# Filling a block-diagonal operand with one VectorE product a tile, in place of eight ScalarE activations a chunk

## The diff under test

ScalarE's `fill_diag` and its calls go. VectorE gets one: after group 3 of each tile it multiplies x0 of the tile, broadcast over the eight rows, by the mask, broadcast over the 39 fields, and so writes the tile's 128 x 312 elements of `diag`, zeros included; the memset of `diag` at the start goes too. Two of the next chunk's seven pair products move to a later place on VectorE (the sixth from after group 7 to after group 8 of tile 1, the seventh from after group 9 of tile 1 to after group 1 of tile 2). TensorE waits for `diag` tile by tile.

```diff
-PAIRS_AT = {(0, 3): 0, (0, 5): 1, (0, 8): 2, (1, 1): 3, (1, 5): 4, (1, 7): 5, (1, 9): 6}
+PAIRS_AT = {(0, 3): 0, (0, 5): 1, (0, 8): 2, (1, 1): 3, (1, 5): 4, (1, 8): 5, (2, 1): 6}
...
+DIAG_AT = 3
...
-            def fill_diag(c, half):
-
-                act.wait_ge(xt_ready, c * 2 + 2)
-                for b in range(half * TB // 2, (half + 1) * TB // 2):
-                    rows = slice(b * D // 32 * 32, b * D // 32 * 32 + 32)
-                    done = nc.scalar.activation(diag[rows, :, b, 0:F], x0t[rows, :, :], ACT.Copy,
-                                                scale=mask[rows, b:b + 1])
-                if half:
-                    done.then_inc(diag_ready, 1)
...
-                        if a < 2 and k == 1 and not first:
-                            fill_diag(c, a)
...
-                act.wait_ge(diag_clear, 2)
-                fill_diag(0, 0)
-                fill_diag(0, 1)
...
+            def fill_diag(t, k, first=False):
+
+                if not first:
+                    dve.wait_ge(g_done, t - (TPC - 1))
+                nc.vector.tensor_tensor(
+                    diag[:, k, :, 0:F],
+                    x0t[:, k, :].rearrange("p (o f) -> p o f", o=1).to_broadcast([128, TB, F]),
+                    mask[:, :].rearrange("p (b o) -> p b o", o=1).to_broadcast([128, TB, F]),
+                    ALU.mult).then_inc(diag_ready, 1)
...
+                        if g == DIAG_AT:
+                            fill_diag(t, k, first)
...
-            nc.vector.memset(diag[:, :, :, :], 0.0).then_inc(diag_clear, 1)
-            dve.wait_ge(diag_clear, 1)
             dve.wait_ge(const_in, 16 * CONST_DMAS)
             nc.vector.tensor_copy(diag[:, :, :, F], mask[:, :].rearrange("p (o b) -> p o b", o=1)
-                                  .to_broadcast([128, TPC, TB])).then_inc(diag_clear, 1)
+                                  .to_broadcast([128, TPC, TB])).then_inc(ones_ready, 1)
...
-                pe.wait_ge(diag_ready, c + 1)
+                pe.wait_ge(ones_ready, 1)
+                pe.wait_ge(diag_ready, t + 1)
```

More of the change, by code:

```diff
@@ L217, in tower_kernel @@
         w1l_ready = sem("w1l_ready")
-        diag_clear = sem("diag_clear")
+        ones_ready = sem("ones_ready")
         pairs_ready = sem("pairs_ready")
```

## What the kernel has to compute

```python
x0 = xk = e                                   # (512, 39, 16)
for W in (f0, f1, f2):
    z = jnp.einsum('bfd,bgd->bfgd', x0, xk).reshape(b, f * g, d)
    cur = jnp.einsum('bpd,pm->bmd', z, W)
    outs.append(cur)
    xk = cur
z = jnp.sum(jnp.concatenate(outs, axis=1), axis=-1)     # (512, 3*128)
h = relu(concatenate([z, dense_ctx], 1) @ W_top1 + b_top1)
h = relu(h @ W_top2 + b_top2)
y = h @ W_top3
```

## The kernel as it stood

| | |
|---|---|
| median of 3 runs | 665.52 us |
| lowest, highest | 663.27, 666.08 us |
| the profiled execution's own time | 665.49 us |
| its span | 663.3 us |
| TensorE busy | 640.5 us (97%) |
| VectorE busy | 526.3 us (79%) |
| GpSimd busy | 502.2 us (76%) |
| ScalarE busy | 429.4 us (65%) |
| chain that ended last | TensorE 83%, GpSimd 8% |

### Profiler output for the unedited kernel

The page is one execution under the profiler, slowest core; times in us unless marked ns, Lnnn a source line. Parts: engine busy times, 40 slices in busy tenths (PEclk is TensorE's granted clock), DMA queues, the critical chain, the costliest instruction groups (busy, mean ns, idle before and its releaser), DMA issues.

```text
span 663.3 us, 13093 instructions
## 1 busy us (share of the span) xinstructions
PE 640.5 (97%) x2571; PEld 471.6 (71%) x2571; DVE 526.3 (79%) x1682; ACT 429.4 (65%) x1356; POOL 502.2 (76%) x517
## 2 busy tenths in 40 slices
PE   6599999999999999999999899999999999999998
PEld 6466777777777777777778677777777777875673
DVE  3657978888787979797988778797989798875782
ACT  2454677676676767666677567676666777785671
POOL 6758888888888888888888788888898874665000
PEclk8889999999999999999999999999999999998999
DMA  6445404050403122130404040312214040200000
GB/s 212 122 132 179 133 8 138 2 141 2 141 3 107 37 71 73 34 109 12 132 3 141 1 136 8 99 45 62 81 26 118 12 130 0 83 1 0 0 1 0
DMA packets 31648, 45.36 MB, mean 68 GB/s; under 512 B 7081, under 2 KB 14748, under 8 KB 31378
## 3 DMA queue, kind: packets, MB, share of 16 engines
q1 hardware_dynamic: 26002, 43.90, 21.5%
q0 software_dynamic: 5632, 1.31, 2.0%
HBM read 42.65 MB, written 2.52 MB: 68 GB/s over the span
## 4 chain that ended last, share of the span: by engine, by line
PE 83%; POOL 8%; issue 2%; ACT 2%; DVE 2%; DMA 1%; SPq 1%; DVEq 0%; ACTq 0%; POOLq 0%
PE Y L798 20%; PE Y L799 19%; PE Y L800 19%; PE X L744 12%; PE MISC L765 5%; POOL emb L368 4%; PE Y L868 1%; POOL sum L394 1%; PE Y L915 1%; POOL sum L390 1%; PE Y L896 1%; PE MISC L754 1%; SPq L308 1%; PE Y L898 1%; PE Y L897 1%
## 5 line engine op out<-in xcount | busy, mean ns | idle before, releaser
L645 DVE SCALAR_TENSOR_TENSOR accd<-Y,x0t,accd 128x128 f32<-128x128 f32 x1216 | 334.8, 342 | 52.6 <-PE Y L800 51.6
L505 ACT ACTIVATE prod<-Y,x0t 128x128 f32<-128x128 f32 x1024 | 291.8, 377 | 59.7 <-PE Y L800 57.2
L798 PE MATMUL Y<-w1h,x1h 128*128 128x512 f32 (+1 forms) x640 | 295.5, 462 | 2.3 <-DVE x1l L681 1.3
L799 PE MATMUL Y<-w1l,x1h 128*128 128x512 f32 (+1 forms) x640 | 247.5, 387 | 0.0
L800 PE MATMUL Y<-w1h,x1l 128*128 128x512 f32 (+1 forms) x640 | 246.8, 386 | 0.0
L368 POOL DMA_INDIRECT emb<-in_tables,rows_now x165 | 165.1, 1001 | 46.5 <-issue 36.0
L798 PEld LDWEIGHTS Y<-w1h,x1h 128*128 128x128 f32 x640 | 120.6, 188 | 48.3 <-DVE accd L645 10.6
L799 PEld LDWEIGHTS Y<-w1l,x1h 128*128 128x128 f32 x640 | 120.8, 189 | 42.7 <-issue 18.3
L800 PEld LDWEIGHTS Y<-w1h,x1l 128*128 128x128 f32 x640 | 120.4, 188 | 24.2
L744 PE MATMUL X<-pairs,w 126*128 126x512 f32 (+1 forms) x224 | 114.3, 595 | 0.4 <-DVE pairs L605 0.4
L475 ACT COPY G<-MISC 128x320 f32 (+1 forms) x64 | 47.5, 742 | 86.9 <-PE MISC L765 85.8
(11 more groups left out here) (103 smaller groups left out, 299.5 us busy)
## 6 DMA issues: line engine op xcount, KB each, us to landing
rot<-x_scratch SPq DMA_DIRECT2D x105, 252.0 KB
spread<-x_scratch SPq DMA_DIRECT2D x15, 252.0 KB
emb<-in_tables,rows_now POOLq DMA_INDIRECT x165, 4.3
w<-in_w SPq DMA_DIRECT2D x1, 2496.0 KB, 11.2
x_scratch<-emb SPq DMA_DIRECT2D x28, 53.6 KB
rot<-x_scratch SPq DMA_DIRECT2D x7, 189.0 KB
x0c<-x_scratch SPq DMA_DIRECT2D x15, 78.0 KB
G<-in_w SPq DMA_DIRECT2D x1, 1024.0 KB, 4.9
```

Of the source, the lines that this page charges most:

```text
L505: done = nc.scalar.activation(prod[:, par, a, i * M:(i + 1) * M], Y[(k * NG + g) % NY][:, i * M:(i + 1) * M], ACT.Copy, scale=x0t[:, k, f: ...
L645: nc.vector.scalar_tensor_tensor(out=acc, in0=src, scalar=x0t[:, k, f:f + 1], in1=other, op0=ALU.mult, op1=ALU.add).then_inc(acc_step, 1)
L798: nc.tensor.matmul(out_y, x1h[:, here], w1h[:, cols], start=True, stop=False)
L799: nc.tensor.matmul(out_y, x1h[:, here], w1l[:, cols], start=False, stop=False)
```

## Measured

New time over old: 1.025, so slower.

The changed kernel takes 680.37 us (median of 5 runs, 679.04 to 684.55) against 664.87 us before in the same comparison: a ratio of 1.025, 95% interval 1.0226 to 1.0274. It is 15.5 us slower. The profiled execution, the slowest of the five (684.55 us), has a span of 682.5 us.

What follows compares the result with a forecast made beforehand. The prediction took TensorE to bound the loop: 665.5 us less 1.0 for the last chunk's stalls and a few tenths of x2 waits gave 664.3 us, range 661.3 to 667.0.

Steps and rivals of the forecast that it cites:

- TensorE bounds the loop: Tile weight loads follow every 0.22 us; in its two idlest 40 us stretches TensorE was busy 38.3 and 39.0.
- ScalarE's eight activations are off the path but in the last chunk: Tile 1 of each chunk: removal gains nothing in middle chunks, half a microsecond spare; 1.0 us back in the last.
- VectorE takes the products without TensorE noticing: VectorE, busy 33 us in 40, comes to 35 and still frees banks more than 1 us before they are wanted.
- The product takes about 0.45 us: VectorE's new 312-element product each tile, between 0.34 us (128 elements) and 0.67 (512); 64 times, 29 us in all.
- The strongest way to be slower: VectorE's tile ends, 0.45 us later, delay GpSimd's sums; TensorE waits once a chunk, 16 times 0.3 us, giving 669 us.
- The two moved pair products hold: VectorE, tiles 1 and 2: freeing banks more than 1 us early should hold with the two pair products moved.

## Looking back

### Why the prediction was wrong

The main cause of the measured outcome: in tile 0 of each chunk VectorE's new product, which fills the block-diagonal `diag`, stands directly ahead of the first pair product of the next chunk (an operand that VectorE forms and TensorE weighs), and waits there for a running GpSimd sum (1.45 us in place of 0.47). TensorE then comes 1.2 us late a chunk for that pair product (13.9 us of idle time in 13 chunks), and the kernel is 15.5 us slower (680.37 against 664.87 us). With the fill of tile 0 moved behind the pair products the kernel took 665.08 us, ratio 1.000; with only GpSimd's order changed, so that a gather in place of a sum ran beside that fill, 669.04 us; with VectorE filling tile 0 alone, and ScalarE the other three as before, 677.44 us.

- **TensorE bounds the loop: right.** Between 80 and 560 us it waited 2.4 us before, for GpSimd's x2 (the second layer's result) alone, and so a late operand costs nearly in full. The prediction read two stretches of 40 us as those in which TensorE idled most, busy for 38.3 and 39.0. A third was as idle: from 43 to 83 us it was busy for 38.27, and there it had its one wait for a pair product, 0.4 us, a sign that these products have little time to spare.
- **ScalarE's eight activations are off the path but in the last chunk, where they cost about 1 us: borne out by the trace.** TensorE's wait of 1.0 us for ScalarE there is gone after. From one of ScalarE's copies of the third layer's result to the next, across tile 1 of the last chunk, its timeline shows 8.53 us before (582.43 to 590.96) and 7.21 after (597.97 to 605.18): 1.3 us back.
- **VectorE takes the products without TensorE noticing, since it empties TensorE's PSUM banks more than 1 us before they are wanted: this step failed.** It looked at one thing that TensorE gets from VectorE, the banks, and at tile 1 alone. The other thing is the pair products. The first one of a chunk ended 0.33 us before TensorE took it, 0.14 of them handover, so any product ahead of it longer than 0.2 us was bound to cost. No wait of TensorE's matmuls for a bank shows in the loop after; the pair product was late, 13 times in the middle of the loop. VectorE's share of busy time (79% before, 84% after) said nothing on it: the kernel with four products a chunk on VectorE and the first one placed later is as fast as the kernel before.
- **The product takes about 0.45 us: right for one by itself (0.47), wrong where it counts.** Its sizes were taken from VectorE operations that read one operand from PSUM. The fill reads both from SBUF, and so it waited for GpSimd's sums: 0.9 us in the mean, 1.45 in tile 0. That two such instructions get in each other's way is a rule of the Trainium skill ("SBUF — State Buffer", section "Who interferes with whom"). The trace before had a sign of it, outside the loop: of the seven pair products of chunk 0, whose factors both lie in SBUF, six took 0.55 to 0.57 us and the one that met a GpSimd sum 0.74. It also showed GpSimd busy with sums at that point of each chunk.

```profile
L605 DVE TENSOR_TENSOR pairs<-rot,spread x7: 545/558/743, 28.3 to 39.8; 126x384 f32<-126x384 f32 x7
```

- **The strongest way to be slower, late ends of tiles that delay GpSimd's x2: the wrong wait.** TensorE's waits for x2 fell from 2.4 to 1.0 us in the loop. The sum of that way, 669 us, was also too small.
- **The two moved pair products hold: right.** Put back in their places they changed nothing (679.21 us; a chunk of 36.88 us, against 36.87).

Sum as it should have been, by rows of before and of after: 14 chunks times 1.25 us, less 1.3 us in the last chunk, is 16.2 us more; with the fourteen chunks as they were measured one by one (15.4 us) it is 14.1. Measured were 15.5.

### What to carry to other kernels

When work is put into an engine's queue, list everything that the bounding engine takes from that queue, with the time between each item's end and its use, and look at the item directly behind the new work; here the smallest spare time decided, not the engine's share of busy time. Before a two-input elementwise operation is moved to VectorE, see where its inputs lie and what GpSimd runs at that moment: with both inputs in SBUF it waited here for the rest of a running GpSimd sum, 1 us in the tile that mattered. An operation whose duration varies from place to place while its shape does not deserves a look: here the profile booked a wait as work.

### What the runs showed of the hardware

- A VectorE product of 128x312 with both inputs in SBUF took 0.47 us with no GpSimd sum running. Where a sum ended more than 0.14 us into it, it ended 0.33 to 0.35 us after that end (51 of 64 products in the changed kernel). The profile shows no idle time for it. Pair products with one input in PSUM kept 0.67 us among the same sums; with both in SBUF, 384 elements, they took 0.55 us, and 1.08 us beside a sum.
- It goes the other way as well: GpSimd work that began while a fill ran took longer. Gathers took 1.13 and 1.20 us in place of 1.00, in the two runs that put gathers beside a fill by a change of GpSimd's order; in the changed kernel the sum that began 0.27 us before the end of tile 0's fill took 1.40 us in place of 1.28.
